# B's rows replicated by DMA and the drive in PSUM, in a selective scan behind two 10,000-node adjacency products

**Profile.** The page is one execution under the profiler, slowest core; times in us unless marked ns, Lnnn a source line. Parts: engine busy times, 40 slices in busy tenths (PEclk is TensorE's granted clock), DMA queues, the critical chain, the costliest instruction groups (busy, mean ns, idle before and its releaser), DMA issues. The chain is left out here.

```text
span 3116.6 us, 29041 instructions
## 1 busy us (share of the span) xinstructions
PE 2879.1 (92%) x9873; PEld 1720.8 (55%) x9873; DVE 2745.4 (88%) x2605; ACT 1792.3 (58%) x2427; POOL 810.9 (26%) x372
## 2 busy tenths in 40 slices
PE   8999999999999999999999999999999999999742
PEld 7777777777777775444444444444444444444421
DVE  7888878888888872189999999999999999999998
ACT  6788788778788873244444444444444444444542
POOL 4100000000000001034444444444444444443444
PEclk9999999999999999999999999999999999999855
DMA  9999999999999999776666666667667666666400
GB/s 341 355 348 356 362 350 353 361 354 352 357 359 350 354 326 324 269 252 234 224 237 234 231 237 224 232 225 238 234 226 240 226 231 226 237 235 203 120 7 7
DMA packets 207512, 828.31 MB, mean 266 GB/s; under 512 B 19186, under 2 KB 79556, under 8 KB 206852
## 3 DMA queue, kind: packets, MB, share of 16 engines
q1 hardware_dynamic: 206804, 826.10, 75.0%
q0 software_dynamic: 560, 0.35, 0.0%
HBM read 816.14 MB, written 10.24 MB: 265 GB/s over the span
## 5 line engine op out<-in xcount | busy, mean ns | idle before, releaser
L1040 PE MATMUL acc<-adjb,node_h 128*128 128x512 f32 (+1 forms) x3120 | 1378.5, 590 | 0.0
L802 DVE TENSOR_TENSOR adj_lo<-adjb,adj_hi 128x1536 fp32r<-128x1536 f32 (+1 forms) x520 | 890.6, 1728 | 213.7 <-ACT adj_hi L539 213.2
L458 POOL TENSOR_TENSOR ysum<-ysum,weighted 128x1024 f32<-128x1024 f32 (+1 forms) x320 | 741.7, 2318 | 1156.4 <-DVE hist L867 1111.8
L1040 PEld LDWEIGHTS acc<-adjb,node_h 128*128 128x128 f32 x3120 | 598.9, 193 | 650.5 <-issue 625.2
L539 ACT ACTIVATE adj_hi<-adjb 128x1536 fp32r<-128x1536 f32 (+1 forms) x520 | 747.8, 1452 | 217.2 <-PE acc L1033 215.4
L867 DVE TENSOR_TENSOR_SCAN hist<-decay,state,drive 128x512 f32<-128x512 f32 (+1 forms) x640 | 793.1, 1278 | 1.8 <-issue 0.4
L1031 PE MATMUL acc<-adj_hi,item_lo 128*128 128x512 f32 (+1 forms) x1560 | 619.5, 397 | 26.5 <-DVE adj_lo L802 24.4
L597 ACT ACTIVATE decay<-dt,Aneg_c 128x512 f32<-128x512 f32 (+1 forms) x640 | 419.5, 703 | 331.1 <-DVE hist L867 327.7
L1032 PE MATMUL acc<-adj_lo,item_hi 128*128 128x512 f32 (+1 forms) x1560 | 601.5, 386 | 0.0
L1033 PE MATMUL acc<-adj_hi,item_hi 128*128 128x512 f32 (+1 forms) x1560 | 600.4, 385 | 0.0
L882 DVE TENSOR_TENSOR weighted<-hist,c_all 128x1024 f32<-128x1024 f32 (+1 forms) x320 | 378.6, 1183 | 5.7 <-PE c_all L1095 5.6
(11 more groups left out here) (125 smaller groups left out, 1694.3 us busy)
## 6 DMA issues: line engine op xcount, KB each, us to landing
adjb<-in_adj_main SPq DMA_DIRECT2D x988, 768.0 KB, 5.7
adjb<-in_adj_last SPq DMA_DIRECT2D x52, 408.0 KB, 4.1
x_in<-in_x SPq DMA_DIRECT2D x19, 256.0 KB, 6.8
x_dram<-x_s SPq DMA_DIRECT2D x19, 256.0 KB, 6.6
x_in<-x_dram SPq DMA_DIRECT2D x19, 256.0 KB, 4.8
out_rows<-x_in SPq DMA_DIRECT2D x19, 256.0 KB, 5.2
node_h<-in_featT SPq DMA_DIRECT2D x3, 1280.0 KB, 9.7
adjr<-in_adj_rest SPq DMA_DIRECT2D x38, 32.0 KB, 5.8
```

The costliest lines, as they stand in the source:

```text
L458: nc.gpsimd.tensor_tensor(y, y, weighted[m % 2][:, :, 0:w], ALU.add).then_inc(summed, 1)
L802: nc.vector.tensor_tensor(adj_lo[:, slot, :, 0:w], adjb[:, slot, :, 0:w], adj_hi[:, k % SPLIT, :, 0:w].bitcast(F32), ALU.subtract).then_in ...
L1040: ins = nc.tensor.matmul(acc[par][:, 0:w], node_h[:, cols], adjb[:, slot, j, 0:w], start=(t == 0), stop=False)
```

**Starting point.**

- time before, median of 3 runs: 3118.06 us (3118.02 to 3119.45)
- the profiled execution: its time, its span: 3118.57 us, 3116.6 us
- 0 to 700 us (layer 0): busy PE, DVE, ACT; DMA: 676.2, 565.2, 549.8 us; share 0.95, 353 GB/s
- 700 to 1270 us (layer 0): busy PE, DVE, ACT; DMA: 557.8, 402.0, 401.1 us; share 0.94, 343 GB/s
- 1500 to 2000 us (layer 1): busy PE, DVE, ACT, POOL; DMA: 470.3, 498.8, 228.9, 209.1 us; share 0.68, 231 GB/s
- 2500 to 2900 us (layer 1): busy DVE: 398.7 of 400 us
- 2900 to 3116 us (last rounds): busy PE, DVE: 98.9, 208.3 of 216 us
- layer 1, VectorE: scan half, drive, weighting: 1301, 1192, 1208 ns each
- layer 1, VectorE front work on 1024 columns: L964, L973, L968, L978; gate L909: 1430, 1411, 1211, 1225; 1412 ns each
- layer 1, VectorE front work on 512 columns: L928, L932: 887, 674 ns each
- landing of an adjacency group of 768 KB, from its issue: 5.7 us (median)

**Task.**

```python
h = relu(_ln(x))
x = x + relu(adj @ (item_feat @ W_item.T + b_item) + h @ W_user.T + b_user)      # layer 0
h = relu(_ln(x))
g = relu(adj @ h @ gcn_w + gcn_b)                                                # layer 1
g = _ln(g) * ln_g + ln_b
xc, z = split(g @ w_in)
u = silu(causal_conv4(xc) + conv_b)
dbc = u @ w_xp                                # 8 of dt, 16 of B, 16 of C
dt = softplus(dbc[:, :8] @ w_dt + b_dt); B = dbc[:, 8:24]; C = dbc[:, 24:]
hst[t] = exp(dt * A) * hst[t-1] + dt * B * u  # scan over the 10000 rows, per channel and state
y = (hst @ C + u * D_skip) * silu(z)
out = x + y @ w_out
```

**Change tried.**

- Layer 0: SPLIT becomes 4. The room comes from layer 1's weights, which now share their place with layer 0's tiles and are loaded, and split into high and low parts, in the round between the layers.
- The 16 rows of B are copied to SBUF by ScalarE, stored in DRAM (32 KB a chunk), and loaded back two states at a time with every partition reading the same 2 rows (512 KB), on ScalarE's DMA queue, into 3 slots of `b_rep`. TensorE's 320 spreads of B go.
- `drive` is one pair of PSUM banks (B's former ones). It is written from two SBUF tiles (`dtu`, `b_rep`), and drive n+1 waits for scan n, the operation just before it.
- GpSimd's addition m no longer waits for scan m+1; in steps with front work it waits for that step's last front operation.
- C's state n+1 is spread in step n (before: state n in step n).

```diff
-SPLIT = 3
+SPLIT = 4
+BSLOTS = 3
+LAST_FRONT = {2: "centre", 4: "scaled", 5: "norm_lo", 7: "conv5", 10: "bc_rest", 11: "bc_low", 12: "dt_sum", 13: "dtu"}
-        drive = [pair(f"drive{k}") for k in range(2)]
+        drive = ctx.enter_context(nc.psum_tensor("drive", [P, HALF, CW], F32))
+        b_rep = place("layer1", "b_rep", [P, BSLOTS, 2, CW])
...
-            def add_up(c, m, nxt, par):
+            def add_up(c, m, par, f, t):
                 pool.wait_ge(weighed, c * NS + (m + 1))
-                if m + 1 < NS:
-                    pool.wait_ge(scanned, c * NS + (m + 2))
-                elif nxt is not None:
-                    pool.wait_ge(scanned, nxt * NS + 1)
+                if t is not None and m == 2:
+                    pool.wait_ge(gated, t + 1)
+                if f is not None and m in LAST_FRONT:
+                    pool.wait_ge(front_dve, dve_at(f, LAST_FRONT[m]))
...
+            def store_b(c):
+                act.wait_ge(front_act, act_at(c, "b_rows"))
+                if c >= 2:
+                    act.wait_ge(drive_ready, (c - 1) * NS)
+                w = width(c)
+                nc.scalar.dma_start(b_dram[c % 2, :, 0:w], rest_s[32:32 + NS, 0:w]).then_inc(b_stored, 16)
+
+            def load_b(c, m):
+                k = (c * NS + m) // 2
+                act.wait_ge(b_stored, (c + 1) * 16)
+                if k >= BSLOTS:
+                    act.wait_ge(drive_ready, 2 * (k - BSLOTS + 1))
+                w = width(c)
+                nc.scalar.dma_start(b_rep[:, k % BSLOTS, :, 0:w],
+                                    b_dram[c % 2, None, m:m + 2, 0:w].broadcast_to([P, 2, w])
+                                    ).then_inc(b_in[k % BSLOTS], 16)
...
                     keep_state(*((t, NS - 1) if n == 0 else (s, n - 1)))
+                    if n % 2 == 1:
+                        load_b(*scan_index(s, f, n + 3))
...
+                        if f >= 1:
+                            act.wait_ge(b_stored, f * 16)
+                        nc.scalar.activation(rest_s[32:64, 0:w], misc[0][32:64, 0:w], ACT.Copy).then_inc(front_act, 1)
...
             def drives(c, m, par):
-                dve.wait_ge(b_spread, c * NS + (m + 1))
+                k = (c * NS + m) // 2
+                dve.wait_ge(b_in[k % BSLOTS], (k // BSLOTS + 1) * 16)
-                if m >= 2 or c >= 1:
-                    dve.wait_ge(scanned, c * NS + (m - 1))
-                nc.vector.tensor_tensor(drive[m % 2][:, :, 0:w], dtu[par][:, :, 0:w],
-                                        b_all[m % 2][:, None, 0:w].broadcast_to([P, HALF, w]),
+                if m >= 1 or c >= 1:
+                    dve.wait_ge(scanned, c * NS + m)
+                nc.vector.tensor_tensor(drive[:, :, 0:w], dtu[par][:, :, 0:w],
+                                        b_rep[:, k % BSLOTS, m % 2:m % 2 + 1, 0:w].broadcast_to([P, HALF, w]),
                                         ALU.mult).then_inc(drive_ready, 1)
...
                     ins = nc.vector.tensor_tensor_scan(hist[m % 2][:, h, 0:w], decay[m % 2][:, h, 0:w],
-                                                       drive[m % 2][:, h, 0:w], state[:, m, h:h + 1],
+                                                       drive[:, h, 0:w], state[:, m, h:h + 1],
                                                        ALU.mult, ALU.add)
...
                     if s is not None:
-                        if n >= 2 or s >= 1:
-                            pe.wait_ge(weighed, s * NS + (n - 1))
-                        spread(s, n, c_all, NS, 1 - par, c_spread)
-                    c, m = scan_index(s, f, n + 2)
-                        spread(c, m, b_all, 0, par if n + 2 >= NS else 1 - par, b_spread)
+                        if n == 0:
+                            spread_c(s, 0, 1 - par)
+                        if n + 1 < NS:
+                            spread_c(s, n + 1, 1 - par)
```

More of the change, by code:

```diff
@@ L10 @@
 F32R = mybir.dt.float32r
-CONSTS = 7
+CONSTS = 5
 P = 128
@@ L36 @@
 FRONT_ACT = ["h", "square", "lnvar", "rstd", "norm", "norm_hi", "xc0", "xc1", "tap0", "tap1", "u", "gate0", "gate1",
-             "skip0", "skip1", "dt_signed", "bc_hi", "bc_mid", "raw0", "abs0", "raw1", "abs1", "dexp", "one_e", "dln"]
+             "skip0", "skip1", "dt_signed", "b_rows", "bc_hi", "bc_mid", "raw0", "abs0", "raw1", "abs1", "dexp", "one_e", "dln"]
 FRONT_DVE = ["centre", "scaled", "norm_lo", "conv0", "conv1", "conv2", "conv3", "conv4", "conv5",
              "dt_pair", "bc_rest", "bc_low", "lost", "dt_sum", "dt", "dtu"]
+LAST_FRONT = {2: "centre", 4: "scaled", 5: "norm_lo", 7: "conv5", 10: "bc_rest", 11: "bc_low", 12: "dt_sum", 13: "dtu"}
 FRONT_PE = ["gcn", "mean", "var", "xc0", "xc1", "z0", "z1", "dbc", "dt0", "dt1"]
@@ L73, in gnn_mamba @@
         x1_dram = nc.dram_tensor("x1_dram", (NODES, D), F32, kind="Internal").ap()
+        b_dram = nc.dram_tensor("b_dram", (2, NS, CW), F32, kind="Internal").ap()
         ctx.enter_context(nc.sbuf_tensor("all_sbuf", [P, (nc.sbuf_usable_end - nc.sbuf_base) // 4 - 32], F32))
@@ L95, in gnn_mamba @@
         ident = both("ident", [P, P])
[L96 to L102, removed]
         ones = both("ones", [1, P])
@@ L138, in gnn_mamba @@
         item_raw = [agg_w, x1_w]
-        w_in_raw = user_w
         small_raw = userT
@@ L147, in pair @@
             return place("layer1", name, [P, HALF, CW])
-        pick = place("layer1", "pick", [P, 2 * NS, P], BF16)
+        mean_w = place("layer1", "mean_w", [P, P])
+        gcn_w_s = place("layer1", "gcn_w_s", [P, D])
+        w_in_hi = place("layer1", "w_in_hi", [P, 2 * DI], F32R)
+        w_in_lo = place("layer1", "w_in_lo", [P, 2 * DI], F32R)
+        w_xp_s = place("layer1", "w_xp_s", [P, HALF, P])
+        w_dt_pair = place("layer1", "w_dt_pair", [4 * RANK, DI], F32R)
+        w_out_s = place("layer1", "w_out_s", [P, HALF, D])
+        pick = place("layer1", "pick", [P, NS, P], BF16)
+        b_rep = place("layer1", "b_rep", [P, BSLOTS, 2, CW])
         u = [pair(f"u{k}") for k in range(2)]
@@ L167, in gnn_mamba @@
         ysum = [pair(f"ysum{k}") for k in range(2)]
+        w_in_raw = decay[0][:, :, :].rearrange("p h w -> p (h w)")[:, 0:2 * DI]
+        w_dt_raw = decay[1][0:4 * RANK, 0, 0:DI]
+        dt_signed_w = decay[1][0:4 * RANK, 1, 0:DI]
         def bank(name):
@@ L173, in gnn_mamba @@
         misc = [bank(f"misc{i}") for i in range(2)]
-        b_all = [bank(f"b_all{i}") for i in range(2)]
+        drive = ctx.enter_context(nc.psum_tensor("drive", [P, HALF, CW], F32))
         c_all = [bank(f"c_all{i}") for i in range(2)]
@@ L193, in gnn_mamba @@
         item_rest_ready = sem("item_rest_ready")
-        w_in_raw_in = sem("w_in_raw_in")
+        late_consts = sem("late_consts")
+        late_weights_in = sem("late_weights_in")
         weights_hi = sem("weights_hi")
@@ L225, in gnn_mamba @@
         conv_tail = sem("conv_tail")
-        b_spread = sem("b_spread")
+        b_stored = sem("b_stored")
+        b_in = [sem(f"b_in{i}") for i in range(BSLOTS)]
         c_spread = sem("c_spread")
@@ L240, in gnn_mamba @@
         block = ctx.enter_context(nc.Block())
-        dt_signed_w = x_in[1].rearrange("p r d -> p (r d)")[0:4 * RANK, 0:DI]
         def width(c):
@@ L264, in chunks0 @@
                 one_chunk(c, c % 2)
-        item_banks = b_all + c_all
+        item_banks = [drive[:, 0, :], drive[:, 1, :]] + c_all
         def items_at(g, all_so_far):
@@ L293, in _ @@
             sp.dma_start(w_userT_s[:, :], w_userT).then_inc(weights_in, 16)
-            sp.dma_start(small_raw[0:4 * RANK, 0:DI], w_dt4).then_inc(weights_in, 16)
             sp.dma_start(dt_rule_c[:, :], dt_rule).then_inc(weights_in, 16)
-            sp.dma_start(w_in_raw[:, :], w_in).then_inc(w_in_raw_in, 16)
             def load_x(c, par):
@@ L410, in _ @@
             nc.gpsimd.memset(ones[:, :], 1.0).then_inc(consts, 1)
-            nc.gpsimd.memset(mean_w[:, :], 1.0 / D).then_inc(consts, 1)
             nc.gpsimd.memset(eps_c[:, :], EPS).then_inc(consts, 1)
             nc.gpsimd.memset(state[:, :, :], 0.0).then_inc(consts, 1)
-            nc.gpsimd.memset(w_xp_s[:, :, :], 0.0).then_inc(consts, 1)
-            pool.wait_ge(consts, 6)
+            pool.wait_ge(consts, 4)
             nc.gpsimd.affine_select(out=ident[:, :], in_=ident[:, :], compare_op=ALU.not_equal, fill=1.0, base=0,
@@ L424, in _ @@
                                         ALU.subtract).then_inc(item_split, 1)
[L427 to L440, removed]
-                pool.dma_start(dst, src).then_inc(weights1_in, 16)
-            def add_up(c, m, nxt, par):
+            for dst, src in [(gcn_b_c[:, :], gcn_b.rearrange("(p a) -> p a", a=1)),
+                             (ln_g_c[:, :], ln_g.rearrange("(p a) -> p a", a=1)),
+                             (ln_b_c[:, :], ln_b.rearrange("(p a) -> p a", a=1)),
+                             (conv_w_c[:, :, :], conv_w.rearrange("(h p) k -> p h k", p=P)),
+                             (conv_b_c[:, :], conv_b),
```

(77 more changed lines are left out.)

**Effect.** The edit saved 0.94% of the run time.

| | before | after |
|---|---|---|
| median time | 3118.04 us | 3089.02 us (3088.09 to 3091.33) |
| ratio, 95% interval | | 0.9906 [0.9894, 0.9919] |
| the profiled execution's span | 3116.6 us | 3087.0 us |

The account below looks back on a forecast made before the run. The prediction took TensorE to bound layer 0 and VectorE layer 1. It summed 3118 - 18 - 24 - 17 + 35 = 3094 us, and with some of layer 0's hidden waiting 3090 us, range 3050 to 3128.

Parts of the forecast that it names:

- layer 0's gain: Layer 0: a fourth high part removes most of TensorE's 24.4 us wait for adj_lo, 18 us, plus some hidden waiting.
- layer 1's part: Layer 1: gains of 24 us and 17 us, against 35 us given back by the drive's wait.
- The step that failed in layer 0: Layer 0: the recorded 24.4 us wait for adj_lo was taken as the stall, 18 us of it counted as gain.
- fear that DMA would take part of the gain back: Layer 0: DMA, already at a share of 0.95 and 353 GB/s, may take back some of the gain; 18 us counted.
- The step that failed in layer 1: Layer 1: drive n+1 waits for the scan just before it, 0.11 us for each of 320 drives, 35 us lost.
- collisions: Layer 1: additions overlapping scans (24 us over 20 chunks) and four front operations (17 us) make them run long; both gains expected.
- The gates and the PSUM drive: Layer 1: the gates remove the front operations' slow-down, 17 us; the drive in PSUM removes the scans', 24 us.
- Loading B's rows by DMA: Layer 1: loads issued some two steps (9 us) before use, DMA share 0.68, so few waits expected.
- The 320 spreads taken off TensorE: Layer 1: worth nothing by themselves, since only VectorE's own stream counts there.
- strongest way to slower: Layer 1: additions on the whole scan, unshielded by PSUM, cost 1.0 us a state, about 3400 us; slower by over 0.2%: 0.22.
- The shield: Layer 1: scans should not slow beside additions, as drive and weighting with one PSUM operand ran beside them at full speed.

**Why the prediction was right in its total and wrong in its parts.**

The predicted time, 3090 us, was within 1 us of the measured 3089.02 us, but that is luck, since two errors cancel: layer 0's gain was put at 22 us (18 for recorded waits and 4 for hidden ones) and is 51 us, and layer 1's part was put at a gain of 6 us and is a loss of 22 us (25 us in the trace between its first scan and last weighting).

**The main cause: the fourth high part (buffer of `adj_hi`) in layer 0.** With SPLIT back at 3 and nothing else undone, the changed kernel took 3139.26 us, 50 us more. With three high parts ScalarE may split a group only when TensorE has released the one three before it. ScalarE's other work (activation tables, normalisation, copies) makes it late at times, VectorE's subtraction follows late, and TensorE stalls: 85 times between 100 and 1100 us. Before one of these stalls ScalarE's timeline, in the kernel before, has a load of an activation table, 1.28 us, ahead of two splits:

```profile
596.94 1.28 ACT L509 ACT_TABLE_LOAD   x1
...
598.35 2.85 ACT L539 ACTIVATE adj_hi<-adjb 128x1536 fp32r<-128x1536 f32 x2
```

VectorE's subtraction, idle for 1.14 us until the first of these splits is done, starts at 599.85:

```profile
599.85 3.43 DVE L802 TENSOR_TENSOR adj_lo<-adjb,adj_hi 128x1536 fp32r<-128x1536 f32 x2 [1.14 <-ACT adj_hi L539]
```

TensorE's next product waits for that subtraction and starts at 601.67 (below). With four high parts, none of those stalls is recorded, and a chunk takes 55.4 us rather than 58.0 (ScalarE's copies of `acc` run from 94.3 to 1196.1 us before and from 91.9 to 1144.7 us after, 19 chunks each).

**The step that failed in layer 0: the recorded idle time was taken as the size of the stalls.** The prediction read 24.4 us of waiting for adj_lo, counted 18 us of that, and put what the recorded time hides at 4 us. This is the stall in TensorE's timeline before:

```profile
600.99 0.39 PE L1033 MATMUL acc<-adj_hi,item_hi 128*128 128x512 f32 x1
601.67 0.50 PE L1031 MATMUL acc<-adj_hi,item_lo 128*128 128x512 f32 x1 [0.28 <-DVE adj_lo L802]
602.01 0.40 PE L1032 MATMUL acc<-adj_lo,item_hi 128*128 128x512 f32 x1
```

and the same work without stall, after:

```profile
601.81 0.39 PE L1075 MATMUL acc<-adj_hi,item_hi 128*128 128x512 f32 x1
602.04 0.39 PE L1073 MATMUL acc<-adj_hi,item_lo 128*128 128x512 f32 x1
602.27 0.39 PE L1074 MATMUL acc<-adj_lo,item_hi 128*128 128x512 f32 x1
```

A product is recorded as 0.39 us long, but products start 0.23 us apart. Idle time is counted from the recorded end, so the first 0.16 us of a stall are hidden, and the first product after it holds the next one up by 0.34 us instead of 0.23. By starts, 600.99 to 602.01, this stall cost 1.02 - 2 x 0.23 = 0.56 us where the profile shows 0.28. It is one of the longer ones: reckoned so from the timeline, the 85 stalls between 100 and 1100 us cost 42 us together, some 0.5 us each, where TensorE's products show 17.7 us of idle time for 68 of them and none for the other 17. The 17.2 chunks of that stretch gained 2.6 us each, 45 us. The Trainium skill, Perfetto Trace Analysis, section Identifying the Most-Contended Engine, says that matmul busy time is a poor measure of how close a kernel is to its bound, since the instructions are pipelined. This trace agrees: 97% is recorded as busy (676.2 of 700 us), and 4% of layer 0's time (51.4 of 1209.7 us) was still to be had. The idle time misleads in the same way.

The prediction's fear that DMA would take part of the gain back did not come true where it can be seen. The rate rose from 355 to 374 GB/s (180 to 300 us), and ScalarE waited for arrivals 148 times between 100 and 1100 us, 79.9 us in all, but in that stretch TensorE has no recorded wait for a split group.

**The step that failed in layer 1: the price of a wait for the operation just before.** With one drive buffer instead of two, drive n+1 must wait for scan n, which VectorE runs just before it. Making the kernel before wait for scan n, not n-1, with nothing else changed, cost 22.4 us (3141.24 against 3118.87 us). That is the whole of what the layer 1 part of the change costs: 22.3 us, by the kernel with the layer 0 part alone (3066.69 us). The prediction had put the wait at 0.11 us a state, 35 us in all, from one pair of front operations (L973 and L978 of the kernel before) of which the second starts 0.03 us after the first one's end. Against it the prediction set 41 us: scans and front operations that run long because a GpSimd addition overlaps them (its collisions) would no longer do so. Nearly all of that did come: in the kernel with the wait alone the scans are 22 us shorter in sum (793.1 to 771.0 us), the four operations L964, L973, L909 and L928 together 15 us (100.0 to 85.2 us), and the convolution's L942, which the prediction did not count, 3 us (82.7 to 79.7). The wait itself costs 0.19 us for each of 320 drives, 61 us gross: by so much the drive's start moves, from 2.37 us behind the scan's start to 2.56 where nothing overlaps the scan. Of these, 0.108 us are recorded as idle and the rest is lost overlap. The net loss and what was regained make 22 + 40 = 62 us, which agrees, though only to some 8 us, since the drives have become 9 us longer in sum (373.5 to 382.9 us). The wait was thus sized 26 us too small. Why it costs more behind a scan than between the two front operations, no run tells.

**The gates and the PSUM drive save nothing that the wait does not.** The gates are the waits by which an addition stays clear of front operations. The prediction credited them and the PSUM drive with the end of the collisions. With the stricter wait alone the collisions end too, since the drive starts later and the addition finishes earlier in what follows. Layer 1 then takes 1796.1 us from its first scan to its last weighting, against 1798.2 us in the changed kernel. The last 2 us lie at the seam of the layers: the changed kernel's second scan comes 12.4 us after its first and not 10.0, but its first comes 2.8 us earlier after layer 0. What the PSUM drive and the gates would gain if the drive did not have to wait for the scan just before it, no run shows.

**What held.** Loading B's rows by DMA costs VectorE next to nothing: 82.6 MB more, in 160 loads that land in 4.9 us (median), issued about two steps before use, with one wait of 1.2 us. The 320 spreads taken off TensorE brought nothing: the stricter wait alone already accounts for layer 1's loss, with no gain beside it. The prediction's strongest way to slower was that additions lying on the whole scan would slow it, unless the drive in PSUM shields it. The shield holds: in the changed kernel the scan pair is 2.44 us long beside an addition, while the kernel before with only its additions moved beside the scans, the drive in SBUF, took 3710.65 us, 592 us more. Its price had been put at 1.0 us a state; the scan pair in fact lost 2.05 us (2.37 to 4.42). The estimate came from an overlap of 0.35 us at the scan's start, and such a tail does not tell what a whole overlap costs. The Trainium skill, SBUF — State Buffer, section Who interferes with whom, has this rule: a VectorE instruction with two SBUF inputs contends with a GpSimd instruction that reads SBUF, and one with at most one SBUF input, outside the 2-port perf modes, does not. The runs agree on both halves, for scans too (4.42 us with two SBUF inputs, 2.44 us with one). The section also calls the shared ports an exclusive lock; here both ran long (the scans by 2.05 us, the addition by 0.9), and no run tells how they take turns.

**What to carry to other kernels.**

Measure a TensorE stall from start to start of its products against the unstalled spacing, not by the recorded idle time: here the difference was 51 us against 24. On an engine that is busy all the time, a buffer reused at once makes an instruction wait for the one just before it. For a drive behind a scan that cost 0.19 us each time here, 61 us over the kernel; before giving up a second buffer, look for what the single one frees that is worth more. And split a bundle of changes by layer: layer 0's half alone takes 3066.7 us, 22 us less than the whole.

**What the runs showed of the hardware.**

- A drive that waits by semaphore for the scan just before it starts 0.19 us later than one that waits for an older scan: 2.56 against 2.37 us from scan to drive, of which the profile records 0.108 us as idle. Between two elementwise operations the step is smaller: L978, which needs the result of L973 just before it, starts 0.03 us after that one's end, where operations that need not wait start 0.08 us ahead of it. The Trainium skill, VectorE: DVE Perf Modes, section The DRAIN you can't avoid, says that semaphores between chained operations cost nothing, by a test with copies; the measurement here differs for this wait, and it decides.
- A scan with its second input in PSUM runs at the speed of one with both in SBUF (2.44 us and 2.46 us for a pair). A product of two SBUF tiles written to PSUM takes as long as one of an SBUF and a PSUM tile written to SBUF (1.23 against 1.22 us, both behind the wait for the scan just before).
- A scan pair with two SBUF inputs beside a GpSimd addition takes 4.42 us, not 2.37, and the addition 3.25 us, not 2.37. An overlap of 0.35 us costs a scan about 0.15 us and a front operation with two SBUF inputs about 0.2 us (L928 takes 887 ns, L932 674); one of 0.13 us costs nothing visible (L928 takes 0.69 us).
